# Attention softmax bounds: four tiles instead of six through a table product, over 128 rows

### What does this kernel compute?

```python
x = x + _L0_xattn_ref(_layernorm(x), ctx_768, ...)   # 16 heads of 8, 154 keys
# inside _L0_xattn_ref:
attn = jnp.einsum('bhqd,bhkd->bhqk', q, k) * scale
attn = jnp.clip(attn, -CLAMP, CLAMP)
attn = jax.nn.softmax(attn, axis=-1)
x = jnp.einsum('bhqk,bhkd->bqhd', attn, v).reshape(B, Nq, Cq)
return x @ Wo + bo
```

### What does the change do?

The table product is made for the first four tiles of a batch instead of the first six, so the wait for the transfers stands before tile 4. `nT` has 128 rows instead of 48, its copy fills all of them, and the table product multiplies all 128 rows of `sel`; rows 48 to 127 of `sel` and of the turned bounds are zero.

```diff
-    nT = sb("nT", [STAT, S], BF16)
+    nT = sb("nT", [P, S], BF16)
...
-    OWN_ROWS = 6
+    OWN_ROWS = 4
...
                 if own:
-                    last = nc.tensor.matmul(ps_s[:, c % 2, :], sel[0:STAT, 4 * g + j if j < G else H + g, :], nT[:], start=False, stop=True)
+                    last = nc.tensor.matmul(ps_s[:, c % 2, :], sel[:, 4 * g + j if j < G else H + g, :], nT[:], start=False, stop=True)
...
             def turn(b):
                 act.wait_ge(turned, b + 1)
 
-                nc.scalar.activation(nT[:], ps_tb[0:STAT, 0, :], ACT.Copy).then_inc(nT_ready, 1)
+                nc.scalar.activation(nT[:], ps_tb[:, 0, :], ACT.Copy).then_inc(nT_ready, 1)
```

### What did one profiled run look like?

The page is one execution under the profiler, slowest core; times in us unless marked ns, Lnnn a source line. Parts: engine busy times, 40 slices in busy tenths (PEclk is TensorE's granted clock), DMA queues, the critical chain, the costliest instruction groups (busy, mean ns, idle before and its releaser), DMA issues. The chain is left out here.

```text
span 630.0 us, 9101 instructions
## 1 busy us (share of the span) xinstructions
PE 460.9 (73%) x2559; PEld 302.2 (48%) x2559; DVE 416.1 (66%) x1011; ACT 239.1 (38%) x539; POOL 179.1 (28%) x211
## 2 busy tenths in 40 slices
PE   3357897979888656777512588634998899999991
PEld 1134222333324234554401455213755799999961
DVE  5777457684777758998788557579486445454435
ACT  1224355655655232332100356272221354545430
POOL 4355542011023411212330000004002677665320
PEclk9976679998999857987755589755599999999996
DMA  7587700000000000000000000001950111112024
GB/s 204 84 159 107 97 1 3 2 1 4 0 7 6 2 1 0 2 0 1 0 0 0 2 0 1 1 0 50 343 143 12 48 45 45 45 42 36 20 74 134
DMA packets 34742, 27.09 MB, mean 43 GB/s; under 512 B 11212, under 2 KB 30231, under 8 KB 34709
## 3 DMA queue, kind: packets, MB, share of 16 engines
q1 hardware_dynamic: 31957, 21.98, 15.3%
q0 software_dynamic: 2752, 4.73, 2.8%
HBM read 20.25 MB, written 6.70 MB: 43 GB/s over the span
## 5 line engine op out<-in xcount | busy, mean ns | idle before, releaser
L2183 DVE TENSOR_TENSOR experts_hT<-experts_sg,experts_ps_u 128x512 f32<-128x512 f32 x39 | 26.8, 688 | 56.9 <-ACT experts_sg L2017 56.9
L1946 PE MATMUL experts_ps_g<-experts_xT,experts_c 128*128 128x128 f32 x312 | 60.5, 276 | 2.9 <-DVE experts_c L2176 1.6
L1947 PE MATMUL experts_ps_u<-experts_xT,experts_c 128*128 128x128 f32 x312 | 60.3, 275 | 0.0
L1844 POOL DMA_INDIRECT experts_x_in<-normal_tokens,experts_x_at x39 | 38.0, 974 | 55.2 <-DVE experts_x_at L2170 43.6
L943 ACT ACTIVATE attend_probs<-attend_ps_s 128x512 f32<-128x512 f32 x80 | 46.2, 595 | 16.2 <-PE attend_ps_s L778 8.6
L1849 POOL DMA_INDIRECT outputs_by_rank<-experts_y_sb,experts_y_at x39 | 40.6, 1042 | 34.8 <-ACT experts_y_sb L2022 21.3
L1946 PEld LDWEIGHTS experts_ps_g<-experts_xT,experts_c 128*128 128x128 f32 x312 | 47.3, 192 | 3.4 <-issue 1.8
L1947 PEld LDWEIGHTS experts_ps_u<-experts_xT,experts_c 128*128 128x128 f32 x312 | 47.4, 192 | 0.0
L920 ACT ACTIVATE attend_moved<-attend_ps_p 128x308 bf16<-128x308 f32 x71 | 29.0, 427 | 43.7 <-PE attend_ps_p L757 43.3
L1957 PE MATMUL experts_ps_y<-experts_c,experts_hT 128*128 128x128 f32 x312 | 43.2, 281 | 0.0
L1063 DVE SCALAR_TENSOR_TENSOR attend_probs<-attend_probs,attend_ps_l 128x512 f32<-128x512 f32 x43 | 29.5, 686 | 18.3 <-PE attend_ps_l L796 16.9
(11 more groups left out here) (393 smaller groups left out, 1085.9 us busy)
## 6 DMA issues: line engine op xcount, KB each, us to landing
experts_w<-in_L_ffn_w_e SPq DMA_DIRECT2D x2, 2048.0 KB, 12.2
att_qs<-q_pieces SPq DMA_DIRECT2D x24, 128.0 KB, 7.4
experts_w<-in_L_ffn_w_e SPq DMA_DIRECT2D x8, 256.0 KB, 6.2
experts_back<-outputs_by_rank SPq DMA_DIRECT2D x8, 256.0 KB, 4.4
q_pieces<-project_qp SPq DMA_DIRECT2D x4, 384.0 KB, 6.3
all_x_res<-in_x SPq DMA_DIRECT2D x4, 256.0 KB, 3.1
normal_tokens<-experts_xn SPq DMA_DIRECT2D x4, 256.0 KB, 3.8
out<-all_x_res SPq DMA_DIRECT2D x4, 256.0 KB, 2.1
```

What stands on the lines that cost most here:

```text
L1844: nc.gpsimd.indirect_dma_start(x_in[:, r, :], None, x_d, bass.IndirectOffsetOnAxis(ap=x_at[:, s:s + 1], axis=0)).then_inc(tile_in[r], 16)
L1946: nc.tensor.matmul(ps_g[:, r % 2, c * P:(c + 1) * P], c1[:, k, c * P:(c + 1) * P], xT[:, k, :], start=True, stop=True)
L1947: last = nc.tensor.matmul(ps_u[:, r % 2, c * P:(c + 1) * P], c3[:, k, c * P:(c + 1) * P], xT[:, k, :], start=True, stop=True)
L2183: nc.vector.tensor_tensor(hT[:, r % R, :], sg[:, r % R, :], ps_u[:, r % 2, :], ALU.mult).then_inc(h_ready, 1)
```

### How long did it take before?

| what | value |
|---|---|
| time, median of 3 runs | 632.88 us (630.35 to 633.5) |
| profiled execution: its time, its span | 631.85 us, 630.0 us |
| busy over the span | TensorE 73%, VectorE 66%, ScalarE 38%, GpSimd 28% |
| attention, 70 to 107 us | of 37 us: TensorE busy 32.64, VectorE 22.66, clock 0.77 |
| attention, 107 to 144 us | of 37 us: TensorE busy 31.00, VectorE 26.63, clock 1.00 |
| attention, 144 to 181 us | of 37 us: TensorE busy 32.10, VectorE 25.35, clock 0.91 |
| bounds products over 48 rows (L785) | 24, median 387 ns |
| copy of the turned bounds to `nT` (L913) | 4, 591 ns each |

### What happened to the run time?

Run time went down by 0.86%.

| | before | after |
|---|---|---|
| median time | 631.20 us (6 runs, 630.35 to 633.5) | 626.25 us (6 runs, 625.44 to 627.13) |
| ratio | | 0.9914, 95% interval 0.9894 to 0.9935 |
| profiled execution: time, span | 631.85, 630.0 us | 625.44, 623.6 us |

The ratio is 5.4 us of 631.2, with an interval of 4.1 to 6.7 us. The forecast was 2.3 us and a range from 627.3 us up.

What follows compares the result with a forecast made beforehand. TensorE was taken to bound the attention stage, the only one affected. Batch 0's 1.1 us plus two thirds of 1.9 us gave about 2.3 us, with nothing for rows or waits: 632.9 - 2.3 = 630.6 us, range 627.3 to 634.0.

Steps and rivals of the forecast that it cites:

- Size without time: Table product and copy to nT in attention: 128 rows instead of 48 stream the same 512 columns, so no time changes.
- The products removed: Attention stage, TensorE: eight of 24 bounds products go, at 0.54 or 0.32 us each; at most 3.0 us, about 2.3 expected.
- two thirds of it would come through: Attention batches after batch 0: TensorE sometimes waits for VectorE, so two thirds of 1.9 us is counted as gain.
- forecast direction, faster: Whole kernel: about 2.3 us faster; over 0.5% faster 0.35, within 0.5% 0.55, over 0.5% slower 0.10.
- The clock: Attention or following stages: one more 6 us half-clock stretch costs about 3 us, giving 633.6 us; no separate chance given.
- No wait for the transfers: Tile 4 in attention: the six small bounds transfers land before its product, so no wait is added.
- 0.8 us of margin: Batch 0, the tightest: last SyncE transfer lands at 77.6 us, tile 4 starts its product at 78.36.

### Why the time fell by twice what was forecast

**The main cause.** Less of the attention stage ran at the half clock, and the weight loads of the table product no longer came late. The first is the larger part, the 3.0 to 3.7 us of the 5.4 that are left when the second is taken off (what the loads saved inside batch 0 is among them): in the two profiles some 24 us of the stage stood at 1.2 GHz before and 10 after, and batches 0 and 2, which held these stretches before, shrank by 2.9 and 3.7 us, against 0.8 each in batches 1 and 3. The second is 1.7 to 2.4 us, read from batches 1 to 3. The 128 rows are enough for both: with that part of the change alone, and six tiles as before, the kernel took 626.03 us against 632.22 beside it, a ratio of 0.9893 (0.9876 to 0.9909), and both parts together gave 626.25. But the four tiles alone, still over 48 rows, took 627.0 us (ratio 0.992), and there the loads were late as before and batch 1 hardly shorter, so that gain came with the clock. The parts don't add up, and how either of them thins out the half clock is not shown.

**The loads.** With 48 rows the weight load of a table product began 0.31 us after the product ahead had started, and the load behind it was late too, so products started 0.32 us apart at the full clock; with 128 rows the load begins together with the product ahead (105.42 and 105.41 us) and they start 0.22 us apart. All 24 such loads were late before (9.4 us of idle time on the load path), and one of 16 after. In a batch wholly at the full clock this is worth 0.8 us (35.7 us down to 34.9, both with six tiles). With sixteen tiles of a batch made this way instead of six, 48 rows took 639.06 us and 128 rows 628.85; in the batch at the full clock 37.4 against 35.7 us, at durations per product that differ by 2%. A product over 64 rows behaved like one over 48 (631.48 us, ratio 0.9996 to the kernel before).

The Trainium skill, "TensorE: Matmul & The Clock Gate", section "The mechanism", says that a weight load is pulled ahead of running products when its row group doesn't conflict or the load targets the background weight buffer, and then that loads overlap with running products only where the row groups differ. The 128-row loads agree with the first. The second is contradicted here: loads over 128 rows started together with a product over 96 rows, in the same rows (105.42 against 105.41 us), while loads over 48 and 64 rows did not. The section "LDWEIGHTS (loading the stationary operand)" of that page says that a load's time goes by its columns and not its rows; the traces agree (93 ns for 48 rows, 98 for 128).

**"Size without time", the claim that 128 rows cost and bring nothing: wrong, and this is the step that failed.** The term stood at zero; alone, the 128 rows made the kernel 6.2 us faster (632.22 to 626.03 us). The claim compared durations (0.38 and 0.39 us), which are alike, while the quantity that the sum itself used for the removed products was the distance between starts. (The 0.38 us was read from the floor products, L796, as no table product had 128 rows yet.) The rows for it stood in the profile before: 0.32 us at a 48-row product, while products over 128 rows that follow one another start 0.21 us apart:

```profile
106.66 0.38 PE L796 MATMUL attend_ps_l<-attend_lT,att_sel 128*128 128x512 bf16 x1
106.87 0.38 PE L796 MATMUL attend_ps_p<-attend_lT,att_sel 128*128 128x512 bf16 x1
```

**The products removed, 3.0 us at most and 2.3 us expected: also wrong as a size.** Over 128 rows four tiles are no faster than six (626.25 and 626.03 us). Over 48 rows they are about 5 us faster, but not by the work removed: batch 1 at the full clock takes 35.7 us with six tiles and 35.6 with four. There 0.3 us of the 0.6 comes back as a new wait for a copy on ScalarE (L920); where the rest goes was not traced. With sixteen tiles, ten more products over 128 rows do cost 0.8 us in such a batch. The 0.32 us that a product occupies was read rightly; that two thirds of it would come through was the guess that fell. So the forecast direction, faster, came out, but by luck: it was forecast from this term alone.

**The clock: named as a risk, came the other way.** The forecast feared one more half-clock stretch and left out that there could be fewer. Fewer there were in the attention stage: in the profiles 17.2 us before and 10.3 after up to 112 us, and a stretch of 7 us in batch 2 (38.7 us long before, 35.0 after) that was absent. Of the 8.2 us gained over the four batches some 2.4 are given back behind them, 1.5 of them between the end of attention and the experts (242.3 us before, 243.8 after). The mean granted clock of the whole execution was 0.837 both times: it is where the half clock falls that differs, not how much of it there is. The clock's share isn't steady. A second profile of the kernel before had the long stretch of batch 0 but none in batch 2, and a kernel with 64-row products and late loads reached 627.8 us in an execution with 43 x 2 x 0.04 = 3.4 us at the half clock in batch 0.

**What stays open.** All 10 executions over 128 rows with four or six tiles lie between 624.3 and 627.1 us, and the four with four tiles over 48 rows between 626.0 and 627.6, while those over 48 rows with six lie between 625.9 and 633.5, mostly above 630. So both parts of the change go with a better clock, and the sixteen-tile kernel over 48 rows had no lower clock in batch 0 than the kernel after. Why there is less of the half clock was not isolated, nor is it excluded that another shift in timing would do the same. At the full clock the loads' own share is 0.8 us each in batches 1 and 2, against either profile of the kernel before where the clock held, and 0.1 to 0.8 in batch 3: 1.7 to 2.4 us of the 5.4. In batch 0 the loads and the clock can't be told apart; the rest came there and with the clock.

**No wait for the transfers: right, but partly by luck.** 0.8 us of margin was read from a batch at the half clock, with a landing 4.6 us after the issue. In the kernel after, the full clock was back at 72.5 us and tile 4 started at 75.47; the last transfer was issued at 72.4 and landed near 75.3, as these transfers took only 2.8 us this time. With the 4.6 us of the forecast tile 4 would have waited. In other profiles they took 2.0 to 4.6 us in batch 0, and 1.8 in batch 1.

### What carries over to other kernels?

Price a product by the distance to the next start and look where its weight load starts: in a stream without waits, a load recorded together with its own product, with idle time before it, is a load that wasn't hidden, and so is the one behind it. Here padding the contraction of a small product from 48 rows to 128, with zeros that were already in place, hid both, and the product streams the same 512 columns. Where one profile shows a stretch at the half clock, take a second profile of the same kernel before counting it for or against a change. And where a stage holds such stretches, let the forecast run both ways: a small change in timing can take one away as well as add one.

### What was not expected of the hardware?

- Weight loads over 48 or 64 rows never started under the product ahead (112 of 112 loads in the kernels with 6 and 16 tiles); those over 96, 102 and 128 rows did, where TensorE streamed bfloat16 products over 96 rows or more without a gap (starts 0.22 us apart from 104.65 to 105.09 us before and from 105.41 to 106.07 after). The price was 0.1 us at the load and 0.1 us at the next one, at the full clock.
- One kernel's executions spread over 625.9 to 633.5 us. In its two profiles batch 2 took 38.7 us with a stretch of 7 us at 1.2 GHz and 35.8 without.
- The clock's stretches in one kernel: the one at 68 to 87 us came in both profiles of the kernel before, the one at 152 to 159 us in one of two.
